# Where row turns and tower steps stand among the bursts, and the last layer in column tiles

### Which function is being tuned?

```python
e = jnp.stack([tbl_f[ids[:, f]] for f in range(32)], axis=1)      # 2048 x 32 x 64
z = jnp.sum(e, axis=-1)                                          # 2048 x 32
xi, xj = e[:, II, :], e[:, JJ, :]                                # 496 pairs
outer = jnp.einsum('bpd,pde,bpe->bp', xi, kernels, xj)
h = jnp.concatenate([z, outer, dense_ctx], axis=1)               # 2048 x 544
h = jnp.maximum(h @ W_top1 + b_top1, 0.0)                        # 512 wide
h = jnp.maximum(h @ W_top2 + b_top2, 0.0)                        # 256 wide
return h @ W_top3                                                # 1 wide
```

### Which lines change?

A turn from the second chunk's on, and a tower step of an earlier chunk, is now placed only right after a burst, at most one of the two behind each burst. The steps stand after units 6, 10, 14 and 18. The first chunk's turns keep their places. The extra turn (dense inputs and row sums) still follows two units behind a chunk's last row turn. The last layer is computed in four 128-sample tiles on four 32-column strips of the array, written to partitions 0, 32, 64 and 96; one copy of all 128 partitions takes it out, to a buffer of its own, and four stores write it.

```diff
-MLP_AT = {5: "h1 first", 7: "h1 second", 10: "h2", 13: "y"}
+MLP_AT = {6: "h1 first", 10: "h1 second", 14: "h2", 18: "y"}
...
-            while turned <= m + 1 and turned < ROWS:
-                turn()
-        if ROWS <= turned < PAIRS and g >= AHEAD + EVERY * (turned - ROWS):
-            if turned < XSLOTS or g > last_unit(turned - XSLOTS):
-                turn()
+            turn()
         while turned <= c * ROWS + m:
             turn()
-        if c > 0 and u in MLP_AT:
-            order.append(("mlp", c - 1, MLP_AT[u]))
         order.append(("unit", g))
         if g >= BURST - 1 + LAG and (g - LAG) % BURST == BURST - 1:
             order.append(("burst", (g - LAG) // BURST))
...
+            if c > 0 and u in MLP_AT:
+                order.append(("mlp", c - 1, MLP_AT[u]))
+            elif ROWS <= turned < PAIRS and g + 1 >= AHEAD + EVERY * (turned - ROWS):
+                if turned < XSLOTS or g > last_unit(turned - XSLOTS):
+                    turn()
...
-        y_sb = h1_sb[0:1, 0, :]
+        y_sb = sb("y_sb", [P, P])
...
                     for k in range(H2 // P):
                         pe.wait_ge(h2_ready, c * (H2 // P) + k + 1)
-                        ins = pe.matmul(ps_t[0:1, 2 * slot, :], w3_sb[:, k:k + 1], h2_sb[:, k, :],
-                                        start=(k == 0), stop=(k == H2 // P - 1))
+                        for t in range(TILES):
+                            ins = pe.matmul(ps_t[32 * t:32 * t + 1, 2 * slot, 0:P], w3_sb[:, k:k + 1],
+                                            h2_sb[:, k, t * P:(t + 1) * P],
+                                            start=(k == 0), stop=(k == H2 // P - 1))
...
-                    if step == "h1 first" and c > 0:
-                        act.wait_ge(y_stored, 16 * c)
...
-                    act.copy(y_sb, ps_t[0:1, 2 * slot, :]).then_inc(y_ready, 1)
+                    if c > 0:
+                        act.wait_ge(y_stored, 16 * TILES * c)
+                    act.copy(y_sb[:], ps_t[:, 2 * slot, 0:P]).then_inc(y_ready, 1)
                     act.wait_ge(y_ready, c + 1)
-                    act.dma_start(y[:, c * CHUNK:(c + 1) * CHUNK], y_sb).then_inc(y_stored, 16)
+                    for t in range(TILES):
+                        at = c * CHUNK + t * P
+                        act.dma_start(y[:, at:at + P], y_sb[32 * t:32 * t + 1, :]).then_inc(y_stored, 16)
...
-            act.wait_ge(y_stored, 16 * CHUNKS)
+            act.wait_ge(y_stored, 16 * TILES * CHUNKS)
```

More of the change, by code:

```diff
@@ L83, in whole_order @@
     turn()
-    extra_at = None
     for g in range(ALL):
```

### What does the profiler show before the change?

The page is one execution under the profiler, slowest core; times in us unless marked ns, Lnnn a source line. Parts: engine busy times, 40 slices in busy tenths (PEclk is TensorE's granted clock), DMA queues, the critical chain, the costliest instruction groups (busy, mean ns, idle before and its releaser), DMA issues.

```text
span 922.3 us, 11302 instructions
## 1 busy us (share of the span) xinstructions
PE 867.5 (94%) x4608; PEld 309.9 (34%) x4608; DVE 632.2 (69%) x580; ACT 69.3 (8%) x113; POOL 484.0 (52%) x518
## 2 busy tenths in 40 slices
PE   0269999989999999999999999999999999999999
PEld 0123333333333333333333333333333333333333
DVE  0147888868824888888852788888881588888850
ACT  0000000000011000100011000001001100000001
POOL 6777777757772677667770677777772300000000
PEclk9979999999999999999999999999999999999999
DMA  2254322211110111111110111111110000000000
GB/s 77 71 153 98 74 49 73 72 21 27 27 27 10 24 26 26 29 25 26 26 26 2 21 25 25 28 25 26 27 25 10 12 1 1 1 1 1 1 1 0
DMA packets 22475, 28.15 MB, mean 31 GB/s; under 512 B 10772, under 2 KB 11540, under 8 KB 22424
## 3 DMA queue, kind: packets, MB, share of 16 engines
q0 software_dynamic: 16384, 16.81, 9.9%
q1 hardware_dynamic: 6032, 10.62, 4.0%
q10 hardware_dynamic: 8, 0.01, 0.0%
HBM read 27.40 MB, written 0.01 MB: 30 GB/s over the span
## 4 chain that ended last, share of the span: by engine, by line
PE 91%; POOL 6%; issue 2%; DMA 0%; DVE 0%; ACT 0%; POOLq 0%; DVEq 0%
PE ps_t L304 50%; PE ps_z L317 25%; PE ps_t L333 8%; POOL x_rows L240 6%; PE ps_x L265 4%; PE ps_t L341 3%; PE ps_t L347 1%; DVE product L393 0%; PE ps_x L273 0%; DMA x_rows<-tbl,ids_sb 0%; DMA ids_sb<-ids 0%; DVE extra_sb L376 0%; ACT z_sb L419 0%; ACT h_sb L442 0%; POOL ident L249 0%
## 5 line engine op out<-in xcount | busy, mean ns | idle before, releaser
L393 DVE TENSOR_TENSOR product<-ps_t,x_sb 128x1024 f32<-128x1024 f32 x512 | 596.1, 1218 | 216.5 <-PE ps_t L304 216.3
L240 POOL DMA_INDIRECT x_rows<-tbl,ids_sb x512 | 483.3, 944 | 241.7 <-issue 161.8
L304 PE MATMUL ps_t<-x_sb,k_sb 64*128 64x512 f32 x2048 | 493.7, 612 | 0.0
L304 PEld LDWEIGHTS ps_t<-x_sb,k_sb 64*128 64x128 f32 x2048 | 183.7, 187 | 270.7 <-issue 156.5
L317 PE MATMUL ps_z<-product,selector 128*32 128x512 f32 x2048 | 247.4, 601 | 1.3 <-DVE product L393 1.3
L317 PEld LDWEIGHTS ps_z<-product,selector 128*32 128x32 f32 x2048 | 53.6, 109 | 174.4 <-issue 103.3
L265 PE MATMUL ps_x<-ident,x_rows 128*128 128x128 f32 x256 | 44.2, 298 | 49.4 <-DMA x_rows<-tbl,ids_sb 48.6
L415 ACT COPY x_sb<-ps_x 128x512 f32<-128x512 f32 x64 | 37.5, 586 | 518.7 <-PE ps_x L265 518.7
L376 DVE TENSOR_REDUCE extra_sb<-x_rows 128x8 f32<-128x512 f32 x64 | 43.2, 677 | 42.2 <-DMA x_rows<-tbl,ids_sb 42.2
L333 PE MATMUL ps_t<-z_sb,w_sb 128*128 128x512 f32 x160 | 70.5, 597 | 0.0
L265 PEld LDWEIGHTS ps_x<-ident,x_rows 128*128 128x128 f32 x256 | 28.3, 146 | 97.8 <-issue 44.7
(11 more groups left out here) (12 smaller groups left out, 4.3 us busy)
## 6 DMA issues: line engine op xcount, KB each, us to landing
k_sb<-kg SPq DMA_DIRECT2D x16, 512.0 KB, 3.7
x_rows<-tbl,ids_sb POOLq DMA_INDIRECT x512
w_sb<-w SPq DMA_DIRECT2D x1, 1280.0 KB, 8.4
w_sb<-w SPq DMA_DIRECT2D x1, 512.0 KB, 9.0
ids_sb<-ids SPq DMA_DIRECT2D x1, 192.0 KB, 4.7
extra_sb<-dense SPq DMA_DIRECT2D x4, 32.0 KB
ids_sb<-ids SPq DMA_DIRECT2D x1, 64.0 KB, 2.0
y<-h_sb ACTq DMA_DIRECT2D x4, 2.0 KB
```

The source lines that it names most:

```text
L240: nc.gpsimd.indirect_dma_start(x_rows[:, g % GSLOTS, t, at:at + D], None, tables[f], bass.IndirectOffsetOnAxis(ap=ids_sb[:, c, n:n + 1], a ...
L304: ins = pe.matmul(ps_t[:, bank + side, :], k_sb[rows, u, :], x_sb[rows, (c * ROWS + left // 2) % XSLOTS, :], start=True, stop=True)
L393: dve.tensor_tensor(product[:, g % PSLOTS, :, :], ps_t[:, bank:bank + 2, :], right, ALU.mult).then_inc(product_ready, 1)
```

### What were the times without the change?

| what | value |
|---|---|
| time, median of 3 runs | 925.93 us (923.98 to 925.96) |
| the profiled execution: time, span | 924.03 us, 922.3 us |
| granted TensorE clock, mean | 0.991 |
| TensorE busy (matmul) | 867.5 us, 94% |
| VectorE busy | 632.2 us, 69% |
| ScalarE busy | 69.3 us, 8% |
| GpSimd busy | 484.0 us, 52% |
| TensorE's share of the chain that ended last | 91% |
| units (L304), bursts (L317), turns (L265), busy | 493.7, 247.4, 44.2 us |
| tower: L333, L341, L347, busy | 70.5, 28.4, 7.5 us |
| end: copy of the last layer (L442), issue of its store (L444) | 0.57, 0.21 us |

### What happened to the run time?

The edit saved 1.7% of the run time.

The kernel after takes 909.07 us (908.90 to 909.28), against 924.95 us for the kernel before: a ratio of 0.9828, 95% interval 0.9815 to 0.9842. Run again later, it was again 909.07 us, against 924.01 us for the kernel before beside it (ratio 0.9836, 0.9820 to 0.9853). The profiled execution took 909.1 us.

A forecast was written before the change was run, and what follows sets the result against it. The prediction took TensorE, with 91% of the chain of waits, to bound the kernel. Its terms, 8.8 - 0.6 + 4.5 - 0.3 = 12.4 us saved, gave 913.5 us, between 910 and 918.

The forecast's parts named there:

- Borders: In TensorE's stream, turns and tower steps that split a group of units: 44 fewer at 0.20 us, 8.8 us saved.
- three new ones: Three of the four extra turns, which stood against a burst, now split a group of units: 0.6 us lost.
- The last layer: Four matmuls per chunk, 1.88 us, overlap as four column tiles in 0.7 us: about 4.5 us saved over four chunks.
- the tail: At the kernel's end, three more store issues at 0.21 us each, mostly paid back by a shorter copy: 0.3 us lost.
- The other side: VectorE's row sum delays products; units wait 0.4 us at 48 turns: 19 us lost, about 932 us; chance of slower 0.02.

### Why was the prediction too small?

The change took 15.9 us off (924.95 to 909.07 us) where 12.4 us were predicted, and the time fell 0.9 us below the range's lower end of 910.0 us. The main cause was named rightly: TensorE's stream has fewer borders between units (the matmuls of four feature pairs) and other work (turns, which are transposes; tower steps; bursts of sums). That is worth about 8.2 us. What failed is the statement that, from the fourth of the forty slices of the page on, TensorE is never idle for long, and with it a sum that holds only borders and the last layer and puts idle time at nothing. One pile-up with 1.93 us of idle time, and the fall of the granted clock behind it, cost about 3.6 us in the trace of the kernel before, and the change removed it. Of the 4.4 us between the forecast of 913.5 us and 909.07 us, another 1.0 us is the starting point: the forecast counts from 925.93 us, the median of three runs, and with a fourth run it is 924.95 us.

- **Borders.** Predicted: 0.20 us for each place where a turn or a tower step cuts a group of units, 44 cuts fewer and three new ones, so 8.2 us net. The order lists have 43 such cuts before (34 turns, eight steps, one place with both) and one after, and three new ones by extra turns: 184 groups of units before and 145 after, 39 fewer. Measured, in the traces from the third burst to the last: the new order alone saved 11.8 us. Taking the pile-up (below) out of the kernel before saved 3.4 us in a list with one group more, so the pile-up itself is about 3.6 us of that, and 8.2 us are left, 0.21 us for each of the 39. The price itself was shown by moving all later turns and steps one unit away from the burst in the kernel after, at the same spacing: 59 groups more, 12.16 us more, 0.206 us each. The Trainium skill's page "TensorEngine Tiling (Array Packing)", section "Key Properties", says that changing the tiling mode drains TensorE; the trace fits that, since a group of units costs 0.2 us however many units it has (1.06 us for one, 3.63 us for four), but no run shows that the drain is what the 0.2 us are.
- **The pile-up, the missing term.** The prediction counted the later turns by a rule of one every seven units, which starts at unit 92. The first of them could not stand there: the first chunk's turns last until unit 98, and the last of them, the extra turn (dense inputs and row sums) and the first later turn stood together there. The extra turn waits for row sums that VectorE makes behind three products. In the kernel before, TensorE idled 1.93 us for them; then its granted clock fell to half for about 3 us, in which a unit and a burst took 1.6 us longer. Its page shows the place, as an 8 among the nines of TensorE's busy tenths and as 1.9 us of idle time in the row of the extra turns. After the change a unit and a burst stand between, the 1.93 us are gone and the clock stays at 1.00. Taking only this out of the kernel before shortened the stretch by 3.4 us of trace, though the run times by 0.4 to 2.4 us; putting only this back into the kernel after cost 2.95 us, 912.02 us against 909.07 us on one chip. With the 0.4 us that the last layer stayed under its estimate taken off, this is about the 3.5 us by which the sum was short. How long the clock falls in untraced runs stays open.
- **The last layer.** Predicted: 0.7 us in place of 1.88 us, about 4.5 us over four chunks, less 0.3 us in the tail, the stretch behind the last burst. Measured: 0.55 us in place of 1.81 us from start to start, and 3.76 us over the three chunks whose last layer lies in the middle. The fourth chunk saved almost nothing: the tail is 30.04 us, before 30.12. There its last half cannot start before ScalarE's last activation ends, and it is 0.60 us shorter from that end to the copy (0.52 us, before 1.12); the copy is 0.30 us shorter (0.27 us, before 0.57), and four store issues take 1.10 us where one took 0.21. So the prediction put 4.2 us on the last layer and its tail together, and 3.8 us came: it counted the fourth chunk's saving in full.
- **The other side.** The prediction named one way in which the change could lose time: row sums that press VectorE's products so late that units wait for a buffer. The units of the kernel after show 0.0 us of idle time.

These lines of the timeline show the tail of the kernel after: the last activation, the second half of the last layer, its copy and the four store issues.

```profile
903.53 0.69 ACT L430 ACTIVATE h_sb<-ps_t,columns_sb 128x512 f32<-128x512 f32 x1 [2.75 <-PE ps_t L332]
904.27 0.40 PE L340 MATMUL ps_t<-h_sb,columns_sb 128*1 128x128 f32 x8 [0.45 <-ACT h_sb L430]
904.74 0.27 ACT L436 COPY y_sb<-ps_t 128x128 f32<-128x128 f32 x1 [0.52 <-PE ps_t L340]
905.03 1.10 ACTq L440 DMA_DIRECT2D y<-y_sb  x4
```

### What carries over to other kernels?

Where one engine sets the time and its stream changes form, count the changes: here each group of units cost 0.2 us beyond its work, and moving work to where the form changes anyway saved about 8.2 us without making anything faster. Read the waits of the binding engine line by line before pricing a reordering, single ones too: one wait of 1.93 us in a span of 922 us, with what the clock did behind it, was the term that was missing. A part that is shortened in the last tail is worth only what its neighbours there leave: about 1.25 us in each chunk in the middle, 0.08 us at the end.

### What did the runs show of the hardware that was not expected?

An idle time of TensorE of 1.93 us, with 0.77 us more behind one short group of transposes, was followed by about 3 us at the lower level of the granted clock, half, in the trace of the kernel before (0.53 in its window) and by about 6.6 us (0.52) in the kernel after with the same idle time put back, so the fall is not of one length. The 0.77 us alone were followed by no fall in any of five traces. The Trainium skill's page "TensorE: Matmul & The Clock Gate", section "Part 1: The HAM clock gate (the "warmup" mystery)", says that the gate follows how busy the array has lately been, and that the same kernel can meet it at different points from run to run; the two traces fit that.
